# Four graph layers on one core: one set of norm operations on GpSimd in place of two, group 6 copied before the early weights, and a bias in bf16 parts

## The chip, the cores and the metric

The kernel runs on one core of a Trainium2 chip. Its time is the device time of one execution in microseconds (us); lower is better. The engines are TensorE (PE, its weight loads PEld), VectorE (DVE), ScalarE (ACT), GpSimd (POOL) and SyncE (SP), which issues the transfers. TensorE's granted clock is given as a share of its full 2.4 GHz, so 0.5 is 1.2 GHz.

## The reference

```python
x = _layernorm(x + _L0(x, adj, W, b), axis=-1)      # GCN: adj_norm @ standardize(x @ W.T + b)
x = _layernorm(x + _L1(x, adj, H_v), axis=-1)       # softmax over neighbours, scores x @ H_v
x = _layernorm(x + _L2(x, adj, W, B), axis=-1)      # weights that are zero for adj >= 1
h = jax.nn.relu(adj @ x @ gcn_w + gcn_b)            # L3, x is (4096, 128), adj (4096, 4096) of 0 and 1
h = (h - mu) * lax.rsqrt(var + EPS) * ln_g + ln_b
x = _layernorm(x + _mamba(h, ...), axis=-1)         # 256 channels, 16 states, a scan over 4096 rows
```

In `_mamba` the state follows `hst = dAt * hst + dBut` row by row, with `y = sum over 16 states of C * hst`, gated and multiplied by `w_out`. With an adjacency of zeros and ones the third layer adds nothing, so the kernel goes from the second layer's norm to the next one with two constants.

## The kernel before, in words

All rows are handled in NC = 8 groups (chunks) of CH = 512 rows, each of four tiles of 128. Every engine runs its own list of instructions, written out by hand; semaphores are the only tie between them.

**`front()`** does layers 0 and 1. While the adjacency streams in, TensorE transposes it and adds up layer 0 for groups 0 to 6 (`entry`); the last group's products come afterwards, in order of the column group k, and after each column group TensorE turns an earlier result back (`back(k)`). Before `back(k)` can run, ScalarE must have copied that group's sums out of PSUM: that is `turned_out(k)` (L605). `back(k)` (L484) then lets VectorE add the rows and take their statistics (`rows_in(k)`, L773 to L783), GpSimd makes scale and bias of them (L393 to L398), and ScalarE applies them (`norm(k)`, L569). VectorE's `score(k)` (L761) is the product of the normed rows with H_v.

Layer 1 is a softmax over neighbours. Its weights are exp(score - shift). The shift is a bound over the first 16 row tiles' scores, made by a GpSimd reduction over partitions (L401). Weights are made in three sets (`weight(i)`, L612); the first, "early" set covers groups 0 to 3. `weight_columns` (L799 to L803) and `weighted` (L809) multiply the rows by them, and `parts` (ScalarE, L619) and `rest_of` (VectorE, L815, L819) split the products into three bf16 parts in `z2`. With group g of `z2` ready (`e_z`), TensorE runs `neighbours` (L524) on it: first six row tiles over groups 0 to 7, with `back(7)` after group 0, then all other row tiles.

**`fast_mamba()`** does layer 3. A turn t is one state n of one chunk c (t = 16c + n, 128 turns). In a turn ScalarE makes the decays dA (L1776), GpSimd the inputs dBu (`pool_main`, L1818), VectorE the scans (L1865), for both halves of the channels. The product with C is made by VectorE (L1872) or, in eight of the sixteen turns of a chunk (`POOL_C`), by GpSimd two turns later (L1826). TensorE sums the products over the states by an identity matmul (`pe_sum`, L1664). Between them lie the steps that prepare the next chunk, each at a turn given by a table (`PE_STEPS`, `ACT_STEPS`, `DVE_STEPS`): "h" is the projection `relu(ax @ gcn_w + gcn_b)`, whose matmul starts with the bias (L1611, a row of ones times `gbbc`), "hn" its norm, "x0" and "x1" the convolution (L1634), and so on. In chunks 0 to 4 TensorE also multiplies the adjacency for the chunk three ahead (`pe_ax`, L907), in turns 9 to 15 with the rest in turn 0 of the next chunk; ScalarE copies it out (L1685) in turn 1.

The norms need `(var + eps) ** -0.5` and a bias of -mean times that. GpSimd makes both for four tiles with four small operations (`pool_norm`, L1789, L1790, L1792, L1794): for the projection of chunk c + 1 in turn 0 of chunk c, and for the output of chunk c - 1 in turn 14. ScalarE applies the output's norm in `act_out` (L1782) in turn 15, and SyncE stores it in turn 1 of the next chunk.

Of the kernel before, what the change touches and what calls it, by code (L numbers as in the profile page):

```python
# [62 lines left out]
def build(nc, x, adj, W0, b0, Hv, W2, B2, gcn_w, gcn_b, ln_g, ln_b, w_in, conv_w, conv_b, w_xp,  # L63
          w_dt, b_dt, A_log, D_skip, w_out, out):
    with ExitStack() as ctx:
# [40 lines left out]
        mvs = sb("mvs", [P, 4, 2])  # L106
        omv4 = sb("omv4", [P, 4, 2])
        hnb = sb("hnb", [P, 4])
        onb = sb("onb", [P, 4])
        lnc = sb("lnc", [P, 2, 4])  # L110
# [1416 lines left out]
        def fast_mamba(m):  # L1527
# [251 lines left out]
            def act_out(act, c):  # L1779
                act.wait_ge(m["orstd"], c + 1)  # L1780
                for q in range(4):
                    last = nc.scalar.activation(osb[:, q * P:(q + 1) * P], osb[:, q * P:(q + 1) * P], ACT.Identity,  # L1782
                                                scale=mst[:, 3, q:q + 1], bias=onb[:, q:q + 1])
# [2 lines left out]
            def pool_norm(pool, k, mv4, nb, i, ready, powered, done):

                pool.wait_ge(ready, k + 1)
# [319 lines left out]
```

## Time and profile before

| | |
|---|---|
| median of 3 runs | 1180.6 us (1180.17 to 1182.0) |
| profiled execution | 1187.2 us, of it span 1185.2 us |
| TensorE busy | 1032.6 us (87%) |
| VectorE busy | 822.2 us (69%) |
| ScalarE busy | 589.9 us (50%) |
| GpSimd busy | 555.1 us (47%) |
| mean granted TensorE clock | 0.929 |

All times inside the program are those of the profiled execution, counted from its span's start. Layers 0 and 1 lie before 550 us, the scan from about 620 us on.

### The profile page before, as it was taken

How to read it: one execution, taken by the hardware profiler on the slowest of the kernel's cores; microseconds unless marked ns; L12 is line 12 of the kernel's file. 1: busy time of each engine (PE TensorE's matmuls, PEld its weight loads, DVE VectorE, ACT ScalarE, POOL GpSimd, SP SyncE). 2: the span in 40 equal slices, each digit the busy share in tenths (PEclk: the TensorE clock that was granted, in tenths of full speed). 3: DMA queues.
4: the chain of work that ended last, by engine and by line, in shares of the span. 5: the costliest groups of instructions: out<-in, count | busy, mean ns of one | idle time of the engine just before them, and what ended most of it. 6: DMA issues, size and time to landing. Idle time of an engine off the chain costs nothing.

```text
span 1185.2 us, 14517 instructions
## 1 busy us (share of the span) xinstructions
PE 1032.6 (87%) x4822; PEld 521.9 (44%) x4822; DVE 822.2 (69%) x1402; ACT 589.9 (50%) x1206; POOL 555.1 (47%) x551
## 2 busy tenths in 40 slices
PE   4786789999979999999987889999999999687573
PEld 3454455554435555554433343434444343333231
DVE  4768889991176654442017678988978888898984
ACT  3557777880034111111155647666575766666541
POOL 0000000000031000000008889989898998999992
PEclk9676789999989999999997999999999999888887
DMA  8748888970000000000012333433433443444441
GB/s 277 236 143 281 286 287 287 320 243 1 1 1 10 1 1 1 1 1 19 1 47 97 120 114 124 145 116 127 121 139 116 139 135 111 131 142 149 134 128 34
DMA packets 64384, 141.18 MB, mean 119 GB/s; under 512 B 8745, under 2 KB 13617, under 8 KB 64305
## 3 DMA queue, kind: packets, MB, share of 16 engines
q1 hardware_dynamic: 64304, 140.22, 36.0%
q8 instruction: 39, 0.64, 0.2%
q14 instruction: 41, 0.33, 0.1%
HBM read 137.57 MB, written 2.62 MB: 118 GB/s over the span
## 4 chain that ended last, share of the span: by engine, by line
PE 25%; POOL 14%; issue 9%; DVE 2%; ACT 1%; POOLq 0%; ACTq 0%; DVEq 0%
PE bank L1664 10%; PE bank L907 9%; POOL z L1818 6%; POOL z L1826 3%; POOL big L1818 2%; PE bank L1634 2%; POOL big L1826 1%; PE bank L1649 1%; DVE bank L1865 1%; POOL big L1802 1%; PE bank L1640 1%; PE bank L1675 1%; DVE z L1872 1%; POOL mst L1792 1%; PE bank L1614 1%
## 5 line engine op out<-in xcount | busy, mean ns | idle before, releaser
L1818 POOL TENSOR_TENSOR z<-big 128x512 f32<-128x512 f32 x184 | 230.4, 1294 | 11.4 <-PE bank L1664 11.0
L1664 PE MATMUL bank<-z,ident 128*128 128x512 f32 x368 | 189.4, 648 | 40.2 <-DVE z L1872 34.4
L1776 ACT ACTIVATE bank<-big,alog 128x512 f32<-128x512 f32 x256 | 166.5, 685 | 40.1 <-DVE big L1854 24.1
L907 PE MATMUL bank<-big,z 128*128 128x512 fp8e4 x768 | 174.7, 381 | 1.0 <-PEq L312 1.0
L524 PE MATMUL bank<-z,big 128*128 128x388 bf16 x1024 | 169.5, 327 | 0.0
L475 PE MATMUL bank<-big,z 128*128 128x512 fp8e4 x672 | 163.8, 390 | 0.1
L579 ACT ACTIVATE z<-z 128x1024 f32<-128x1024 uint32 x128 | 134.7, 1054 | 41.1 <-DVE q_mem L660 40.9
L1865 DVE TENSOR_TENSOR_SCAN bank<-bank,state,z 128x512 f32<-128x512 f32 x94 | 116.8, 1282 | 42.7 <-POOL z L1818 17.7
L731 DVE CAST big<-bank 128x1024 fp8e4<-128x1024 bf16 x96 | 117.0, 1220 | 32.3 <-PE bank L499 31.0
L1664 PEld LDWEIGHTS bank<-z,ident 128*128 128x128 f32 x368 | 72.8, 204 | 135.1 <-issue 60.2
L524 PEld LDWEIGHTS bank<-z,big 128*128 128x128 fp8e4 x1024 | 99.1, 97 | 69.9
L499 PE MATMUL bank<-ident_bf,q_mem 128*128 128x128 bf16 x1024 | 92.3, 244 | 39.5 <-DVE q_mem L660 39.1
L907 PEld LDWEIGHTS bank<-big,z 128*128 128x128 bf16 x768 | 74.4, 98 | 100.5 <-issue 21.3
L1865 DVE TENSOR_TENSOR_SCAN z<-bank,state,z 128x512 f32<-128x512 f32 x90 | 110.6, 1269 | 11.4 <-issue 5.2
L1826 POOL TENSOR_TENSOR z<-z,big 128x512 f32<-128x512 f32 x90 | 113.6, 1298 | 9.2 <-ACT state L1758 9.1
L389 POOL TENSOR_TENSOR dinv<-deg,neg_half 128x4 f32<-128x4 f32 x8 | 10.8, 1344 | 217.1 <-DVE deg L696 217.1
L499 PEld LDWEIGHTS bank<-ident_bf,q_mem 128*128 128x128 bf16 x1024 | 75.4, 110 | 74.0 <-DVE q_mem L660 57.4
L475 PEld LDWEIGHTS bank<-big,z 128*128 128x128 bf16 x672 | 64.6, 100 | 65.8 <-issue 6.1
L1818 POOL TENSOR_TENSOR big<-big 128x512 f32<-128x512 f32 x72 | 90.6, 1298 | 0.2
L660 DVE TENSOR_SCALAR q_mem<-z 128x1024 bf16<-128x1024 f32 x128 | 85.4, 683 | 3.4 <-PE bank L499 2.5
L1664 PE MATMUL bank<-big,ident 128*128 128x512 f32 x144 | 73.9, 641 | 15.8 <-DVE big L1872 15.8
L409 POOL TENSOR_TENSOR st_b<-miss,neg_half 128x4 f32<-128x4 f32 x8 | 8.1, 1015 | 141.0 <-DVE miss L886 141.0
(210 smaller groups left out, 1280.5 us busy)
## 6 DMA issues: line engine op xcount, KB each, us to landing
z<-in_adj_dram SPq DMA_DIRECT2D x128, 512.0 KB, 4.8
big<-bc_rows SPq DMA_DIRECT2D x256, 256.0 KB, 3.4
out_dram<-q_mem SPq DMA_DIRECT2D x8, 256.0 KB, 2.5
z<-in_L_gnn_conv_w_dram SPq DMA_DIRECT2D x1, 512.0 KB, 3.7
bc_rows<-big SPq DMA_DIRECT2D x8, 64.0 KB, 3.0
win<-in_L_gnn_w_in_dram SPq DMA_DIRECT2D x1, 256.0 KB, 2.6
wout<-in_L_gnn_w_out_dram SPq DMA_DIRECT2D x1, 128.0 KB
big<-in_L_gnn_W_dram SPq DMA_DIRECT2D x1, 64.0 KB, 1.8
```

What stands on the lines that cost most here:

```text
L475: last = nc.tensor.matmul(acc(k)[:, :], z, at8[:, 4 * k:4 * k + 4, jb, :], start=(jb == 0 and part == 0), stop=(jb == T - 1 and part == 2))
L499: last = nc.tensor.transpose(bank[p % 2][:, :].bitcast(BF16)[:, b * P:(b + 1) * P], q01[:, p % 2, b * P:(b + 1) * P], ident_bf[:, :])
L524: last = nc.tensor.matmul(row_bank(r)[:, 0:ZW], at8[:, r, jb, :], z2[:, jb, 0:ZW], start=(jb == 0), stop=(jb == T - 1))
L579: nc.scalar.activation(a, a.bitcast(U32), ACT.Copy, scale=2.0 ** -23, accum_out=miss[:, p:p + 1]).then_inc(bits_sum, 1)
L660: nc.vector.tensor_scalar(q01[:, p % 2, :], a, 1.0, None, ALU.is_equal).then_inc(q_rdy, 1)
L731: nc.vector.tensor_copy(big[:, p * PW:(p + 1) * PW], bank[p % 2][:, :].bitcast(BF16), saturate=False)\
L907: last = nc.tensor.matmul(l3_bank(k)[:, :], z1[:, jb, part * D:(part + 1) * D], at8[:, 4 * k:4 * k + 4, jb, :], start=(i == 0), stop=(i == ...
L1664: nc.tensor.matmul(Y[h][:, :], ident[:, :], w_pairs[pair(t)][h], start=first_of_chunk(t), stop=last_of_chunk(t)).then_inc(m["summed"], 1)
L1776: nc.scalar.activation(decay(t, h)[:, :], own(c)["dt"][h], ACT.Exp, scale=Aneg[:, h, n:n + 1])\
L1818: nc.gpsimd.tensor_tensor(w_pairs[pair(t)][h], own(c)["dtu"][h], bs[t % BUFS], ALU.mult)\
L1826: nc.gpsimd.tensor_tensor(w, w, cs_[s % BUFS], ALU.mult).then_inc(m["prod_p"], 1)
L1865: nc.vector.tensor_tensor_scan(w if is_pool(t) else dA, dA, w, state[:, h, n:n + 1], ALU.mult, ALU.add)\
```

## The change

Three edits, and scratch tiles that share memory for them.

1. `pool_norm` takes a projection h, an output o, or both. Statistics, scales and biases of the two lie beside each other in tiles of eight columns. In turn 0 of chunks 2 to 6 one set of four operations on eight columns serves the projection of the next chunk and the output of the chunk before last; chunk 7's turn 0 has a set for output 5 alone. Outputs 6 and 7 keep sets of their own (turn 14 of chunk 7, and the end). `act_out(c - 2)` moves to turn 4, its store to turn 6.
2. In `front()`, `turned_out(6)` and `norm(5)` stand ahead of `weight(0)` on ScalarE, and `score(5)` ahead of `weight_columns(0)` and `weighted(0)` on VectorE.
3. The bias of "h" is split once into three bf16 parts of 32 rows each (`bias3`), by six VectorE operations at the head of the scan's program. The bias matmul multiplies 96 rows in bf16 by a broadcast column of `sel` in place of one row of f32.

```diff
-                    for k in range(6):
+                    for k in range(7):
                         turned_out(k)
                         if k >= 1:
                             norm(k - 1)
                     weight(0)
-                    turned_out(6)
-                    norm(5)
                     parts(0)
...
                     rows_in(6)
+                    score(5)
                     weight_columns(0)
                     weighted(0)
-                    score(5)
                     rest_of(0)
...
-                    nc.tensor.matmul(PB[:, :], ones_f[0:1, :], gbbc[0:1, :].unsqueeze(1).broadcast_to([1, 4, P]),
-                                     start=True, stop=False)
+                    if k == 0:
+                        pe.wait_ge(m["bias_rdy"], 1)
+                    nc.tensor.matmul(PB[:, :], sel[:, 0:1].broadcast_to([96, P]),
+                                     bias3[:, :].unsqueeze(1).broadcast_to([96, 4, P]), start=True, stop=False)
...
+            def pool_norm(pool, call, h, o):
+
+                lo, hi = (0 if h is not None else 4), (8 if o is not None else 4)
+                if h is not None:
+                    pool.wait_ge(m["hvar"], h + 1)
+                if o is not None:
+                    pool.wait_ge(m["ovar"], o + 1)
+                nc.gpsimd.tensor_tensor(st8[:, 0, lo:hi], mv8[:, lo:hi, 1], lnc[:, 0, lo:hi], ALU.add).then_inc(m["npow"], 1)
+                nc.gpsimd.tensor_tensor(nb8[:, lo:hi], mv8[:, lo:hi, 0], lnc[:, 1, lo:hi], ALU.mult).then_inc(m["npow"], 1)
+                pool.wait_ge(m["npow"], 3 * call + 2)
+                nc.gpsimd.tensor_tensor(st8[:, 1, lo:hi], st8[:, 0, lo:hi], neg_half[:, lo:hi], ALU.pow)\
+                    .then_inc(m["npow"], 1)
+                pool.wait_ge(m["npow"], 3 * call + 3)
+                nc.gpsimd.tensor_tensor(nb8[:, lo:hi], nb8[:, lo:hi], st8[:, 1, lo:hi], ALU.mult).then_inc(m["rstd"], 1)
...
-                        if n == 1 and c >= 2:
+                        if n == 6 and c >= 2:
                             store(c - 2)
...
-                        if n == 15 and c:
+                        if n == 4 and c >= 2:
+                            act_out(act, c - 2)
+                        if n == 15 and c == NC - 1:
                             act_out(act, c - 1)
...
-                        if n == 0 and c + 1 < NC:
-                            pool_norm(pool, c + 1, mvs, hnb, 0, m["hvar"], m["hpow"], m["hrstd"])
+                        if n == 0:
+                            pool_norm(pool, c + 1, c + 1 if c + 1 < NC else None, c - 2 if c >= 2 else None)
                         if n == 15 and c + 1 < NC:
                             pool_dtu(pool, c + 1)
-                        if n == 14 and c:
-                            pool_norm(pool, c - 1, omv4, onb, 2, m["ovar"], m["opow"], m["orstd"])
+                        if n == 14 and c == NC - 1:
+                            pool_norm(pool, NC + 1, None, c - 1)
...
+                    left = osb[0:96, 0:P]
+                    seq(nc.vector.tensor_copy(bias3[:, :], gbbc[0:96, :]))
+                    seq(nc.vector.tensor_tensor(left, gbbc[0:96, :], bias3[:, :], ALU.subtract))
+                    seq(nc.vector.tensor_copy(bias3[32:64, :], left[32:64, :]))
+                    seq(nc.vector.tensor_copy(bias3[64:96, :], left[64:96, :]))
+                    seq(nc.vector.tensor_tensor(left[64:96, :], left[64:96, :], bias3[64:96, :], ALU.subtract))
+                    nc.vector.tensor_copy(bias3[64:96, :], left[64:96, :]).then_inc(m["bias_rdy"], 1)
```

What the change does to the order on the engines is seen at three places. First, ScalarE in `front()`. L605 is `turned_out`, L569 `norm`, L612 `weight`, L619 `parts`. Before:

```order
L569 ACTIVATE xs<-xs,miss,st_b 128x128 x4
L612 ACTIVATE st_a<-srow,shift 128x16
L605 COPY z<-bank 128x512
L569 ACTIVATE xs<-xs,miss,st_b 128x128 x4
L619 CAST z<-z 128x4x128
```

and of the change, where these lines are L571, L614, L607 and L621:

```order
L571 ACTIVATE xs<-xs,miss,st_b 128x128 x4
L607 COPY z<-bank 128x512
L571 ACTIVATE xs<-xs,miss,st_b 128x128 x4
L614 ACTIVATE st_a<-srow,shift 128x16
L621 CAST z<-z 128x4x128
```

The copy of group 6 and the norm of group 5 have moved ahead of the first set of weights.

Second, GpSimd from turn 13 of chunk 5 to turn 0 of chunk 6 (L1802 is the product dt times u for the next chunk). Before:

```order
L1818 TENSOR_TENSOR z<-big 128x512 x2
L1789 TENSOR_TENSOR mst<-omv,lnc 128x4
L1790 TENSOR_TENSOR onb<-omv,lnc 128x4
L1792 TENSOR_TENSOR mst<-mst,neg_half 128x4
L1794 TENSOR_TENSOR onb<-onb,mst 128x4
L1818 TENSOR_TENSOR z<-big 128x512 x2
L1826 TENSOR_TENSOR big<-big 128x512 x2
L1802 TENSOR_TENSOR big<-big 128x512 x2
L1818 TENSOR_TENSOR z<-big 128x512 x2
L1789 TENSOR_TENSOR mst<-mvs,lnc 128x4
```

and of the change (L1825, L1833 and L1809 are the same operations as L1818, L1826 and L1802):

```order
L1825 TENSOR_TENSOR z<-big 128x512 x4
L1833 TENSOR_TENSOR big<-big 128x512 x2
L1809 TENSOR_TENSOR big<-big 128x512 x2
L1825 TENSOR_TENSOR z<-big 128x512 x2
L1795 TENSOR_TENSOR w0T<-mv,lnc 128x8
L1796 TENSOR_TENSOR nb<-mv,lnc 128x8
L1798 TENSOR_TENSOR w0T<-w0T,neg_half 128x8
L1801 TENSOR_TENSOR nb<-nb,w0T 128x8
```

The set between the two products of turns 14 and 15 is gone, and the one of turn 0 has eight columns.

Third, ScalarE in turns 3 to 5 of a chunk (L1709 and L1711 copy z, L1758 and L1760 keep the state's last column, L1712 and L1714 are "x0"). Before:

```order
L1709 COPY big<-bank 128x512
L1776 ACTIVATE bank<-big,alog 128x512 x2
L1758 COPY state<-z 128x1 x2
L1776 ACTIVATE bank<-big,alog 128x512 x2
L1758 COPY state<-z 128x1 x2
L1712 ACTIVATE big<-bank,cb 128x512
```

and of the change:

```order
L1711 COPY big<-bank 128x512
L1778 ACTIVATE bank<-big,alog 128x512 x2
L1760 COPY state<-z 128x1 x2
L1784 ACTIVATE q_mem<-q_mem,nb,w0T 128x128 x4
L1778 ACTIVATE bank<-big,alog 128x512 x2
L1760 COPY state<-z 128x1 x2
L1714 ACTIVATE big<-bank,cb 128x512
```

The four operations of the output's norm now stand between the decays of turn 4 and turn 5.

## Rows read from the trace of the kernel before

**Rows 1.** Stretches: us, busy of PE, PEld, DVE, ACT, POOL, clock, DMA.
```profile
400.00:500.00 100.00, 100.00 (x607) 58.65 (x606) 53.90 (x200) 14.52 (x31) 8.55 (x18) 1.00 0.00 1
...
1050.00:1100.00 50.00, 39.74 (x94) 17.04 (x93) 44.34 (x54) 34.82 (x76) 49.84 (x45) 0.91 0.38 127
```

**Rows 2.** Timeline of TensorE after layer 0: start, us, what, idle before it.
```profile
338.76 2.75 PE L475 MATMUL bank<-big,z 128*128 128x512 fp8e4 x12
347.37 1.12 PE L484 MATMUL bank<-ident,z 128*128 128x128 f32 x4 [5.86 <-ACT z L605]
...
368.37 4.12 PE L524 MATMUL bank<-z,big 128*128 128x388 bf16 x24
...
372.77 52.51 PE L524 MATMUL bank<-z,big 128*128 128x388 bf16 x317
```

**Rows 3.** Stretches of 1 us there; the granted clock is third from last.
```profile
344.00:345.00 1.00, 0.00 (x0) 0.00 (x0) 0.01 (x2) 0.00 (x0) 0.00 (x0) 0.52 0.00 0
350.00:351.00 1.00, 1.00 (x4) 0.41 (x3) 0.90 (x7) 0.00 (x0) 0.00 (x0) 0.56 0.00 0
```

**Rows 4.** Timeline of ScalarE there.
```profile
340.12 1.65 ACT L569 ACTIVATE xs<-xs,miss,st_b 128x128 f32<-128x128 f32 x4 [1.91 <-POOL miss L398]
346.54 0.31 ACT L612 ACTIVATE st_a<-srow,shift 128x16 f32<-128x16 f32 x1 [4.77 <-DVE shift L829]
346.75 0.57 ACT L605 COPY z<-bank 128x512 f32<-128x512 f32 x1
355.32 1.65 ACT L569 ACTIVATE xs<-xs,miss,st_b 128x128 f32<-128x128 f32 x4 [8.00 <-POOL miss L398]
```

**Rows 5.** Timeline of VectorE there.
```profile
352.35 0.69 DVE L809 TENSOR_TENSOR z<-xs,st_a 128x512 f32<-128x512 f32 x1
...
358.95 0.69 DVE L819 TENSOR_TENSOR z<-z 128x512 bf16<-128x512 f32 x1
```

**Rows 6.** Timeline of GpSimd there.
```profile
353.41 0.29 POOL L393 TENSOR_TENSOR st_a<-miss,lnc 128x4 f32<-128x4 f32 x1 [7.17 <-issue]
```

**Rows 7.** Timeline at the head of the scan's program, TensorE and VectorE.
```profile
565.36 1.12 PE L1611 MATMUL bank<-gbbc,ones_f 1*128 1x512 f32 x2
...
561.34 2.20 DVE L2027 TENSOR_TENSOR z<-win,z 128x256 f32<-128x256 f32 x4 [3.81 <-DMA z<-in_L_gnn_conv_w_dram]
```

**Rows 8.** The chain that ended last, in chunk 3: start, us, what.
```profile
866.58 1.98 PE bank L1664 x4
...
893.33 1.05 PE bank L1611 x2
...
895.47 2.59 PE bank L907 x12
...
910.54 2.60 PE bank L907 x12
```

**Rows 9.** Timeline of VectorE in chunks 3 to 5.
```profile
863.43 2.52 DVE L1865 TENSOR_TENSOR_SCAN bank<-bank,state,z 128x512 f32<-128x512 f32 x2 [2.39 <-POOL z L1818]
...
909.28 0.76 DVE L1879 SCALAR_TENSOR_TENSOR bank<-big,dsk,bank 128x512 f32<-128x512 f32 x1 [1.63 <-PE bank L1664]
...
1015.24 2.52 DVE L1865 TENSOR_TENSOR_SCAN z<-bank,state,z 128x512 f32<-128x512 f32 x2 [1.29 <-issue]
```

**Rows 10.** Timeline of GpSimd in chunks 3, 5 and 6.
```profile
847.32 2.50 POOL L1826 TENSOR_TENSOR z<-z,big 128x512 f32<-128x512 f32 x2 [3.59 <-ACT state L1758]
...
1028.55 0.24 POOL L1789 TENSOR_TENSOR mst<-omv,lnc 128x4 f32<-128x4 f32 x1
...
1030.26 2.50 POOL L1818 TENSOR_TENSOR z<-big 128x512 f32<-128x512 f32 x2
...
1059.01 2.54 POOL L1818 TENSOR_TENSOR z<-big 128x512 f32<-128x512 f32 x2
```

**Rows 11.** The chain that ended last, in chunk 6.
```profile
1058.25 1.73 PE bank L1664 x4
```

**Rows 12.** Timeline of ScalarE in turn 5 of chunk 3.
```profile
852.63 1.30 ACT L1776 ACTIVATE bank<-big,alog 128x512 f32<-128x512 f32 x2
```

More of the change, by code:

```diff
@@ L105, in build @@
         mv = sb("mv", [P, 2])
[L106 to L110, printed above, removed]
+        mv8 = sb("mv8", [P, 8, 2])
+        mvs, omv4 = mv8[:, 0:4, :], mv8[:, 4:8, :]
+        nb8 = sb("nb8", [P, 8])
+        hnb, onb = nb8[:, 0:4], nb8[:, 4:8]
+        lnc = sb("lnc", [P, 2, 8])
         mst = sb("mst", [P, 4, 4])
+        st8 = w0T[:, D - 16:D].rearrange("p (a k) -> p a k", a=2)
         ones_f = sb("ones_f", [1, P])
@@ L122, in build @@
         shift = sb("shift", [P, 1])
-        wr = sb("wr", [P, T])
+        wr = w0T[:, D // 2:D // 2 + T]
+        bias3 = w0T[0:96, 0:D // 2].bitcast(BF16)
         bcol = sb("bcol", [P, 1])
@@ L392, in _ @@
                         pool.wait_ge(f_var, k + 1)
-                        nc.gpsimd.tensor_tensor(st_a[:, four], mvk[:, four, 1], lnc[:, 0, :], ALU.add).then_inc(f_pow, 1)
-                        nc.gpsimd.tensor_tensor(nbk[:, four], mvk[:, four, 0], lnc[:, 1, :], ALU.mult).then_inc(f_pow, 1)
+                        nc.gpsimd.tensor_tensor(st_a[:, four], mvk[:, four, 1], lnc[:, 0, 0:4], ALU.add).then_inc(f_pow, 1)
+                        nc.gpsimd.tensor_tensor(nbk[:, four], mvk[:, four, 0], lnc[:, 1, 0:4], ALU.mult).then_inc(f_pow, 1)
                         pool.wait_ge(f_pow, 3 * k + 2)
@@ L409, in _ @@
                         nc.gpsimd.tensor_tensor(st_b[:, four], mvk[:, four, 1], neg_half[:, 0:4], ALU.pow).then_inc(g_pow, 1)
-                        nc.gpsimd.tensor_tensor(nbk[:, four], mvk[:, four, 0], lnc[:, 1, :], ALU.mult).then_inc(g_pow, 1)
+                        nc.gpsimd.tensor_tensor(nbk[:, four], mvk[:, four, 0], lnc[:, 1, 0:4], ALU.mult).then_inc(g_pow, 1)
                         pool.wait_ge(g_pow, 2 * k + 2)
@@ L1691, in act_prep @@
                 elif step == "hn":
-                    act.wait_ge(m["hrstd"], k + 1)
+                    act.wait_ge(m["rstd"], k + 1)
                     for q in range(4):
                         last = nc.scalar.activation(hbuf[:, q * P:(q + 1) * P], hbuf[:, q * P:(q + 1) * P], ACT.Identity,
-                                                    scale=mst[:, 1, q:q + 1], bias=hnb[:, q:q + 1])
+                                                    scale=st8[:, 1, q:q + 1], bias=hnb[:, q:q + 1])
                     last.then_inc(m["hn"], 1)
@@ L1779, in act_out @@
             def act_out(act, c):
[L1780 removed]
+                act.wait_ge(m["rstd"], c + 4)
                 for q in range(4):
                     last = nc.scalar.activation(osb[:, q * P:(q + 1) * P], osb[:, q * P:(q + 1) * P], ACT.Identity,
[L1783 removed]
+                                                scale=st8[:, 1, 4 + q:5 + q], bias=onb[:, q:q + 1])
                 last.then_inc(m["o_rdy"], 1)
[L1786 to L1794 removed]
+            def pool_norm(pool, call, h, o):
[11 more added lines that the diff above has]
+                nc.gpsimd.tensor_tensor(nb8[:, lo:hi], nb8[:, lo:hi], st8[:, 1, lo:hi], ALU.mult).then_inc(m["rstd"], 1)
             def pool_dtu(pool, k):
```

12 lines of the change are left out of this document (3 added, 9 removed).

## Prediction

> **What bounds the kernel now.** I read the busy time by stretches first, then the chain that ended last, then the timelines where the change acts. TensorE has no idle time from the end of layer 0 on: 100.00 of 100.00 us between 400 and 500 [rows 1]. What it loses earlier stays lost, and what it gains there reaches the end of `front()`. Ahead of that stretch it has one long gap: its 12 matmuls from 338.76 are through at about 341.5, and `back(6)` starts at 347.37 after 5.86 us of waiting for ScalarE's copy of group 6 [rows 2]. That copy stands behind the early weights, which waited 4.77 us for the shift [rows 4].
>
> In the scan there are two regimes. In chunks 1 to 4 the chain goes along TensorE: in chunk 3 from 866.58 to 913.14 without a break (910.54 + 2.60) [rows 8], and the bias matmul lies inside. GpSimd waits 3.59 us once in such a chunk, and VectorE 1.63 us at the gate, for TensorE's last sums [rows 9, 10]. From chunk 5 on TensorE has no adjacency left to multiply. GpSimd is busy for 49.84 of 50 us there, TensorE for 39.74 [rows 1].
>
> **Edit 2, group 6 first.** `norm(4)` starts at 340.12 and takes about 1.55 us until the next operation can start, so `turned_out(6)` runs from 341.7 to 342.25 instead of 346.75 to 347.32 [rows 4]. Its input was ready: TensorE had finished column group 6 before the matmuls of 338.76. `back(6)` then starts at 342.3, 5.07 us sooner. From there to the end of layer 0 TensorE needs 21.0 us (347.37 to 368.37) [rows 2]. A part of that ran at half clock: the granted clock was 0.52 from 344 to 345, after 2.5 us of idleness, and still 0.56 from 350 to 351 [rows 3]. The work between 347.37 and about 350.6, 3.2 us, would take 1.6 us at full clock. The 0.8 us of gap that remain should not lower the clock, which held through the first 2.5 us of this one. So layer 0 ends at 342.3 + 19.4 = 361.7, 6.7 us sooner.
>
> What is late next? The early weights now stand behind `norm(5)`, and that waits for GpSimd, which comes back from its reduction only at 353.41; `norm(5)` runs from 355.32 to 356.97 as before [rows 4, 6]. So `weight(0)` moves from 346.54 to 356.95, and `weighted(0)` from 352.35 [rows 5] to 357.3 + 1.2 for the weight columns (five small operations) = 358.5, 6.15 us later. Before, however, the products lay waiting: ScalarE casts them only after `norm(5)`, at 356.9. The new chain is product 0.69, cast 0.6 (as the copy of this size, 0.57 [rows 4]), rest 0.69, cast 0.6 behind group 1's, last rest 0.69, with 0.2 of handovers: group 0 of `z2` is ready at 362.0, against 358.95 + 0.69 = 359.64 [rows 5]. TensorE arrives at 361.7 and waits 0.3. Its 24 matmuls take 3.96 (368.37 to about 372.33) [rows 2] and end at 366.0. `back(7)` needs `turned_out(7)`, which stands on ScalarE behind `norm(6)` and the casts of groups 2 and 3; moved back with the rest these end at 366.0, and the copy at 366.6. After 0.45 of transposes the long stretch starts at 367.05 instead of 372.77. **Gain 5.7 us.** Bounds: 6.7 if neither wait occurs; 4.1 if the clock falls all the same (1.6 less). All later groups of `z2` move 2 to 6 us along with it and are needed 4 us apart, so they add no wait.
>
> **Edit 3, the bias.** The f32 bias takes 1.05 us on the chain [rows 8]. A bf16 matmul of 512 columns is the nearest thing in the trace: 12 of L907 take 2.59, 0.216 each [rows 8]. That saves 0.83. No row has 96 rows in bf16 before an f32 matmul; the f32 bias costs 0.19 over an ordinary f32 matmul of this size (1.73 for two of them, 0.86 each [rows 11]), perhaps a weight load that is not overlapped, and if the new one pays half of that too the saving is 0.75. I take 0.8, with 0.64 and 1.05 as ends. It counts where TensorE is the path: chunk 0's own bias, at 565.36 [rows 7], and those in turn 13 of chunks 0 to 4. The two others (for chunk 1 at the head, for chunk 7 in chunk 5) stand where TensorE waits for others. Six times 0.8 is **4.8 us** (3.8 to 6.3). Each chunk can give it: VectorE's 1.63 at the gate is more than 0.8, and GpSimd has 3.59. The six VectorE operations at the head are each smaller than a quarter of the 2.20 us for four [rows 7]; six take 1.2 to 3.3 us from 557.5, and TensorE asks for the bias at 565.36, nearly 8 us later. They also fit mostly into the 3.81 us in which VectorE waits for conv_w [rows 7]. Cost nothing.
>
> The row prices the f32 bias at 1.05 us. The Trainium skill (FP8 and Floating Point Precision, TensorE Precision Notes) says that true FP32 takes four passes through the array; by pass counts alone the bias would save three quarters of 0.86, which is 0.64, and the sum would be 1.0 us smaller (1171.0). The trace agrees with four passes for ordinary matmuls (0.86 against 0.216) and shows the 0.19 on top for this one.
>
> **Edit 1, the norms.** A set of four operations takes 1.7 us (1028.55 to 1030.26) [rows 10]. There were 16 sets, now there are 11, five of them with eight columns. Bounds for the growth of such a set: nothing, and another 1.7. In chunks 1 to 4 GpSimd's time is not on the chain, and its wait of 3.59 only becomes longer. In chunks 5 to 7, where it is the bound, two sets go (turn 14 of chunks 5 and 6) and one comes (turn 0 of chunk 7): at most 1.7. I expect almost none of it. In chunk 5 VectorE works through from 1015.24 to the gate almost without idle time, and the gate releases TensorE, whose sums end at 1059.98 (1058.25 + 1.73) [rows 9, 11]. GpSimd's second product of the pair from 1059.01 starts half way, at about 1060.2 [rows 10]; it needs that sum. If GpSimd comes 1.7 sooner, it waits here for TensorE. The tie is within 0.3 us. In chunk 6 it saves one set and pays it back in chunk 7. **Gain 0.1 us.** The growth hides in the same slack of about 1.5.
>
> `act_out` in turn 4 puts 1.65 us (the same form of operation as `norm`) [rows 4] ahead of the decay of turn 5, which was made at 852.63 [rows 12]. The scan of turn 5 becomes 0.2 late, "x0" about 0.7, still just in time for TensorE's "x1"; the scan of turn 7 at 863.43 had waited 2.39 for GpSimd [rows 9], which takes this up. Cost nothing, up to 0.3 a chunk. The store in turn 6 finds its data ready.
>
> **Sum.** 5.7 + 4.8 + 0.1 = 10.6 us. The profiled execution of 1187.2 us (span 1185.2 and 2.0 around it) would become 1176.6. It lies 6.6 above the median of the runs shown; I carry the difference over to the median: 1180.6 - 10.6 = **1170.0**.
>
> **Rivals.**
> - *The bias gives only its passes.* 0.64 in each of six places instead of 0.8: 1171.0. The 0.19 more might stay, as a cost of changing the number of rows. Chance 0.14.
> - *GpSimd's saved time arrives.* If VectorE, released sooner in turns 14 and 15, reaches the gate sooner, then the two sets less and one more come through: 1.7 less 0.1 counted, 1168.4. For it: GpSimd's 49.84 of 50. Against it: VectorE without slack before the gate. 0.08.
> - *The weights become the bound.* Should group 0 of `z2` follow `weight(0)` by its full 10.4 us, it is ready at 370.0, the long stretch starts at 374.5, 1.7 later than now, and the time is 1180.6 + 1.7 - 4.9 = 1177.4. Against it: before, the products waited 3 us for ScalarE, which was itself waiting for GpSimd. 0.08.
> - *Slower: the output's norm in turn 4 sits on the path.* If the 1.65 us on ScalarE delay the scans of chunks 2 to 7 in full, that is 9.9; and if TensorE's gap before the sums at 866.58 grows with it in chunks 2 to 4, the clock can fall as at 344 and cost about 2 more in each. 9.9 + 6 - 10.6 = +5.3: 1185.9. It decides as soon as the scan of turn 7 waits for ScalarE instead of GpSimd, for which its decay must come more than those 2.39 us late. 0.05.
> - *As forecast*: 0.65, own range 1167.5 to 1172.5.
>
> **How the numbers follow.** About 0.2% (2.4 us) is what a measurement of this kernel can tell from no change. Below 1178.2 lie the forecast, the first two rivals, and most of the third: faster 0.92. Same 0.04, slower 0.04. The range for 8 in 10 takes in the forecast's own, the second rival and the ends of the terms (front 4.1 to 6.7, bias 3.8 to 6.3) and leaves the last two rivals out: 1166.5 to 1174.5.
>
> **What would show it.** `back(6)` at about 342.3 with a clock of 1.00 through 340 to 350; the first matmul of L524 waiting under 1 us; the long stretch from about 367. The bias on the chain at 0.2 to 0.3 us, and each of chunks 1 to 4 shorter by 0.8. GpSimd waiting about 1.5 us for a sum early in chunk 6, and over 4 us once in chunks 2 to 4. Wrong would be: TensorE waiting several us for `z2`, VectorE waiting for ScalarE in turn 5, or a scan stage that shrinks by much more than 5 us.

## The result

| | before | changed | ratio, 95% interval |
|---|---|---|---|
| median | 1180.17 us (1176.12 to 1182.49, 7 runs) | 1169.55 us (1164.04 to 1181.53, 7 runs) | 0.9904 [0.9879, 0.9929] |
| again, with the experiments | 1180.99 us (1175.0 to 1192.3, 31 runs) | 1169.68 us (1165.53 to 1178.42, 9 runs) | 0.9912 [0.9883, 0.9940] |

Forecast were 1170.0 us and a range of 1166.5 to 1174.5. The first profiled execution of the changed kernel took 1181.53 us, 12 above its own median, and counts as a slow run, the second (1168.52 us) as a fast one, so neither span is compared as a whole: both are read below stage by stage, from marks that lie inside a stage. The ratio is an estimate over all rounds of runs, and the quotient of two medians can differ from it by up to 0.0015. The second measurement was set down beforehand at a ratio of 0.9906, with 0.986 as the rival if the three edits didn't add up; 0.9912 came.

### The profile page after: what moved, and what is told of

Same layout as the page of the kernel before. It is cut to its first block, busy times and chain, and to the rows that moved or that the text cites. A ratio compares the mean times of both kernels' runs of the same rounds, so it can differ in the third digit from the quotient of the medians.

```text
span 1179.7 us, 14493 instructions
## 1 busy us (share of the span) xinstructions
PE 1028.7 (87%) x4814; PEld 523.3 (44%) x4814; DVE 824.7 (70%) x1408; ACT 589.1 (50%) x1206; POOL 551.0 (47%) x531
## 4 chain that ended last, share of the span: by engine, by line
PE 24%; POOL 12%; issue 10%; DVE 4%; ACT 2%; POOLq 0%; ACTq 0%; DVEq 0%
PE bank L1666 9%; PE bank L907 9%; POOL z L1825 5%; POOL z L1833 2%; PE bank L1636 2%; POOL big L1825 2%; POOL big L1833 1%; DVE bank L1872 1%; PE bank L1677 1%; PE bank L1651 1%; POOL big L1809 1%; PE bank L1642 1%; DVE z L1872 1%; ACT bank L1778 1%; POOL w0T L1798 1%
## 5 line engine op out<-in xcount | busy, mean ns | idle before, releaser
L1825 POOL TENSOR_TENSOR z<-big 128x512 f32<-128x512 f32 x184 | 229.1, 1276 | 9.9 <-PE bank L1666 9.5
L907 PE MATMUL bank<-big,z 128*128 128x512 fp8e4 x768 | 175.1, 382 | 1.0 <-PEq L314 1.0
L526 PE MATMUL bank<-z,big 128*128 128x388 bf16 x1024 | 169.5, 327 | 1.1 <-DVE z L819 1.1
L526 PEld LDWEIGHTS bank<-z,big 128*128 128x128 fp8e4 x1024 | 99.1, 97 | 71.1 <-issue 1.4
L1833 POOL TENSOR_TENSOR z<-z,big 128x512 f32<-128x512 f32 x90 | 112.6, 1276 | 11.8 <-ACT state L1760 11.8
L1825 POOL TENSOR_TENSOR big<-big 128x512 f32<-128x512 f32 x72 | 89.8, 1278 | 0.2
```

Source lines behind the costliest of these rows:

```text
L526: last = nc.tensor.matmul(row_bank(r)[:, 0:ZW], at8[:, r, jb, :], z2[:, jb, 0:ZW], start=(jb == 0), stop=(jb == T - 1))
L907: last = nc.tensor.matmul(l3_bank(k)[:, :], z1[:, jb, part * D:(part + 1) * D], at8[:, 4 * k:4 * k + 4, jb, :], start=(i == 0), stop=(i == ...
L1825: nc.gpsimd.tensor_tensor(w_pairs[pair(t)][h], own(c)["dtu"][h], bs[t % BUFS], ALU.mult)\
L1833: nc.gpsimd.tensor_tensor(w, w, cs_[s % BUFS], ALU.mult).then_inc(m["prod_p"], 1)
```

## The profile after

**The front.** ScalarE and TensorE after layer 0, as in [rows 2, 4] (start, us, what, idle before it and what ended it):

```profile
343.84 1.65 ACT L571 ACTIVATE xs<-xs,miss,st_b 128x128 f32<-128x128 f32 x4 [1.91 <-POOL miss L400]
345.40 0.56 ACT L607 COPY z<-bank 128x512 f32<-128x512 f32 x1
359.68 1.65 ACT L571 ACTIVATE xs<-xs,miss,st_b 128x128 f32<-128x128 f32 x4 [13.72 <-POOL miss L400]
```

and TensorE beside it, `back(6)`, `neighbours` over group 0 and `back(7)`:

```profile
346.01 0.66 PE L486 MATMUL bank<-ident,z 128*128 128x128 f32 x4 [0.78 <-ACT z L607]
...
366.56 4.12 PE L526 MATMUL bank<-z,big 128*128 128x388 bf16 x24 [1.09 <-DVE z L819]
370.91 0.66 PE L486 MATMUL bank<-ident,z 128*128 128x128 f32 x4 [0.23 <-ACT z L607]
371.40 0.82 PE L526 MATMUL bank<-z,big 128*128 128x388 bf16 x4
```

The stage starts 3.72 us later here (the adjacency stage ahead of it took longer), so count from `norm(4)`: `back(6)` comes 2.17 us after it instead of 7.25, and the long stretch 27.56 instead of 32.65. The front gained 5.09 us. The granted clock did not fall in these ten microseconds, as the first row below shows (us, busy of PE, PEld, DVE, ACT, POOL, clock, DMA). The second row is the stretch of chunk 6 that stands in [rows 1] for the kernel before: GpSimd still works 49.02 of 50 us there, and TensorE 40.10.

```profile
340.00:350.00 10.00, 8.44 (x43) 3.98 (x42) 7.15 (x41) 4.05 (x10) 1.81 (x5) 1.00 0.01 2
...
1045.00:1095.00 50.00, 40.10 (x92) 16.82 (x91) 44.49 (x53) 35.32 (x77) 49.02 (x40) 0.90 0.45 146
```

GpSimd stands idle twice around the reduction over partitions, once before it and once before the next operation, and the profile shows nothing that it waits for ("issue"). I call these its two stays. They were longer here than in the kernel before, 6.05 and 7.65 us against 5.79 and 7.17 (the second is in [rows 6]), and the early weights now depend on both:

```profile
349.86 0.37 POOL L403 PARTITION_ALL_REDUCE srange<-srange  x1 [6.05 <-issue]
...
357.88 0.19 POOL L395 TENSOR_TENSOR st_a<-miss,lnc 128x4 f32<-128x4 f32 x1 [7.65 <-issue]
```

**The bias.** TensorE in turn 13 of chunk 1, in the kernel before:

```profile
754.32 1.88 PE L1664 MATMUL bank<-big,ident 128*128 128x512 f32 x4
756.13 1.12 PE L1611 MATMUL bank<-gbbc,ones_f 1*128 1x512 f32 x2
757.18 1.16 PE L1614 MATMUL bank<-gw,big 128*128 128x128 f32 x8
758.18 2.75 PE L907 MATMUL bank<-big,z 128*128 128x512 fp8e4 x12
```

and in the changed kernel:

```profile
750.57 1.88 PE L1666 MATMUL bank<-big,ident 128*128 128x512 f32 x4
752.28 0.38 PE L1613 MATMUL bank<-w0T,sel 96*128 96x512 bf16 x1
752.50 1.05 PE L1616 MATMUL bank<-gw,big 128*128 128x128 f32 x8
753.40 2.75 PE L907 MATMUL bank<-big,z 128*128 128x512 fp8e4 x12
```

From one start to the next, the bias took 1.05 and takes 0.22. The sums ahead of it end 0.10 sooner (1.81 and 1.71 to the bias's start), and the eight products behind it 0.10 (1.00 and 0.90). Together 3.86 became 2.83: 1.03 us. Between the convolutions of successive chunks the period went from 68.56 to 67.52 us (four times).

The six VectorE operations that split the bias cost nothing, as VectorE still waits for conv_w behind them:

```profile
556.11 0.22 DVE L2035 CAST w0T<-gbbc 96x128 bf16<-96x128 f32 x1 [6.79 <-PEq L314]
...
557.52 0.22 DVE L2040 CAST w0T<-q_mem 32x128 bf16<-32x128 f32 x1
560.04 1.15 DVE L2043 TENSOR_TENSOR z<-win,z 128x256 f32<-128x256 f32 x2 [2.30 <-DMA z<-in_L_gnn_conv_w_dram]
```

**The norms.** GpSimd from chunk 5 on, as in [rows 10]:

```profile
976.52 2.50 POOL L1833 TENSOR_TENSOR big<-big 128x512 f32<-128x512 f32 x2 [1.92 <-ACT state L1760]
...
1024.10 2.49 POOL L1833 TENSOR_TENSOR big<-big 128x512 f32<-128x512 f32 x2 [0.89 <-ACT state L1760]
...
1032.00 1.64 POOL L1798 TENSOR_TENSOR w0T<-w0T,neg_half 128x8 f32<-128x8 f32 x1
...
1088.82 2.49 POOL L1833 TENSOR_TENSOR z<-z,big 128x512 f32<-128x512 f32 x2 [0.90 <-ACT state L1760]
...
1096.72 1.01 POOL L1798 TENSOR_TENSOR w0T<-w0T,neg_half 128x4 f32<-128x4 f32 x1
```

The power on eight columns takes 1.64 us, on four 1.01; the other three operations stay at 0.20. The new thing is the two waits of 0.9 us in turn 15 of chunks 5 and 6, for ScalarE's copy of the state of turn 13; in the kernel before there was none after that of 3.60 us at 984.43. From that wait to the last product the way is 176.08 us before (984.43 to 1160.51) and 177.04 now (976.52 to 1153.56).

**`act_out` in turn 4** costs nothing. It runs at 846.80 in chunk 3, and the scan of turn 7 waits for GpSimd (2.40 us) as it did before (2.39, [rows 9]):

```profile
857.59 2.52 DVE L1872 TENSOR_TENSOR_SCAN bank<-bank,state,z 128x512 f32<-128x512 f32 x2 [2.40 <-POOL z L1825]
```

## The experiments

Five pieces of the span are used to read all of them: the adjacency stage (to `norm(4)`), the front (to the long stretch of `neighbours`), the head with chunks 0 to 4 (to the first product of "x0" in chunk 5), the last chunks (to the last product on GpSimd), the tail. Differences to before in us, each from one profiled execution; before has 340.12, 32.65, 615.76, 171.98, 24.69.

| kernel | front | head, chunks 0-4 | last chunks | tail | sum of the four | timed ratio |
|---|---|---|---|---|---|---|
| changed | -5.09 | -6.54 | +0.96 | +1.45 | -9.2 | 0.9904 [0.9879, 0.9929] |
| changed, again | -5.86 | -6.23 | +1.75 | +1.42 | -8.9 | 0.9912 [0.9883, 0.9940] |
| front alone | -6.38 | -1.59 | +0.06 | -2.19 | -10.1 | 0.9932 [0.9895, 0.9969] |
| bias alone | -0.16 | -9.07 | +1.07 | -1.88 | -10.0 | 0.9895 [0.9864, 0.9925] |
| norms alone | -0.15 | -0.11 | +0.95 | -1.16 | -0.5 | 1.0006 [0.9974, 1.0039] |
| front and bias | -6.41 | -6.57 | +0.11 | -0.70 | -13.6 | 0.9857 [0.9809, 0.9905] |
| copy first | -6.79 | -0.07 | -0.07 | +0.05 | -6.9 | 0.9946 [0.9918, 0.9974] |
| bias f32, 128 rows | -0.13 | -5.63 | +0.58 | -0.39 | -5.6 | 0.9946 [0.9910, 0.9981] |
| one turn to VectorE | -0.17 | -0.07 | -2.54 | -0.31 | -3.1 | 0.9964 [0.9943, 0.9985] |
| last norm in the gap | -6.13 | -6.03 | +0.90 | -1.45 | -12.7 | 0.9915 [0.9885, 0.9945] |
| combination, one turn | -6.79 | -9.14 | -1.97 | -1.54 | -19.4 | 0.9837 [0.9820, 0.9854] |
| combination, two turns | -6.79 | -9.15 | -4.20 | +0.64 | -19.5 | 0.9831 [0.9812, 0.9850] |

The adjacency stage is left out of the sum: it ended between 328.19 and 343.90 us, with no edit of it in any kernel, and twice differently for the same code (343.84 and 330.54). So a single execution varies here by more than any of the edits gives.

### Each edit alone, and the two that gain

The front alone is edit 2 of the change, the bias alone edit 3, the norms alone edit 1, each with the rest as in the kernel before.

> Edit 2 alone. My theory, from the two traces: TensorE reaches back(6) without its gap of 5.86 us and keeps full clock (6.7 us), but group 0 of z2 comes about 1.1 us after TensorE asks for it and the copy of group 7 0.2 to 0.6 us late, so 5.1 us are gained: ratio 0.9957. Rival 1, the clock falls all the same: 3.5 us, 0.9970. Rival 2, the profile's 5.1 are an accident of its slow adjacency stage, and the weights cost more: under 3 us.

Measured: 1172.33 us against 1180.79, 0.9932 [0.9895, 0.9969]. The front gives 6.38 us, 1.3 more than in the changed kernel's profile. GpSimd's two stays were 5.63 and 6.78 us there, 1.29 shorter together, and TensorE reached `z2` without a wait:

```profile
337.62 0.37 POOL L401 PARTITION_ALL_REDUCE srange<-srange  x1 [5.63 <-issue]
344.77 0.19 POOL L393 TENSOR_TENSOR st_a<-miss,lnc 128x4 f32<-128x4 f32 x1 [6.78 <-issue]
```

TensorE there:

```profile
353.48 4.12 PE L524 MATMUL bank<-z,big 128*128 128x388 bf16 x24
357.80 0.66 PE L484 MATMUL bank<-ident,z 128*128 128x128 f32 x4 [0.19 <-ACT z L605]
358.29 1.98 PE L524 MATMUL bank<-z,big 128*128 128x388 bf16 x11
```

So the gain of edit 2 depends on how long the two stays are in that execution: 12.41 us there and 6.38 of gain, 12.93 in the second profile of the changed kernel (wait 0.32, gain 5.86), 13.70 in the first (wait 1.09, gain 5.09).

> Edit 3 alone. My theory: each f32 bias also holds up the weight load ahead of it and the one behind it, 0.2 us each, and bf16 with 96 rows does neither; 1.05 us in each of six places, 6.3 us in all, ratio 0.9947, and chunks 1 to 4 last 67.5 us each instead of 68.57. Rival, the four passes alone: 0.64 in each, 3.8 us, ratio 0.9968, chunks of 67.9.

Measured: 1170.06 us, 0.9895 [0.9864, 0.9925]: more than expected. Chunks 1 to 4 gave 1.05 to 1.08 each, as expected (the theory's 0.2 us ahead and 0.2 behind are 0.10 each in the rows above; the rest is the product's own). The head and chunk 0 gave 2.17 and 2.64 instead of 1.05 each. The difference of 2.7 us is TensorE's clock, which the section on the clock shows. In the last chunks this kernel lost 1.07 us, and again it is waiting: GpSimd, which had no wait there before, waits 0.39 us in turn 15 of chunk 5 and 0.71 in turn 15 of chunk 6. So such waits come without edit 1 too.

> Edit 1 alone. My theory: nothing gained. In chunks 1 to 4 GpSimd is not the bound; from chunk 5 on it waits about 0.9 us in turn 15 of chunks 5 and 6 for ScalarE's copy of the state, where the removed set of 1.7 us stood, and the power on eight columns takes 1.64 us instead of 1.01. From GpSimd's wait at the head of chunk 5 to its last product it needs 177 us instead of 176: about 1 us slower, ratio 1.0008 (1.000 to 1.002). Rival, the saved sets arrive: two less and one more, 1.6 us faster, ratio 0.9986.

Measured: 1180.50 us, 1.0006 [0.9974, 1.0039]. The time can't tell +1 from 0; the profile shows the same place and size as the changed kernel: 977.84 to 1154.87, 177.03 us, with both waits of 0.9. That the loss is edit 1's rests on this profile.

> Edits 2 and 3 without edit 1. My theory: 5.1 + 6.3 = 11.4 us faster than before, ratio 0.9903, and 1 us faster than the whole change. Rival, the norms give time: this kernel is 1.6 us slower than the whole change, ratio 0.992.

Measured: 1163.95 us (1161.2 to 1166.43, 6 runs), 0.9857 [0.9809, 0.9905]. The two edits add up without loss (front -6.41, then -6.57), and without the norms GpSimd's last way is 176.19 us, with one wait of 0.18. By the median this is 5.6 us faster than the changed kernel, but the intervals overlap (0.9879 to 0.9905). The profiles differ by 4.4 to 4.7 us in sum. 0.85 to 1.6 of it lie in the last chunks, where edit 1 acts; 0.5 to 1.3 lie in the front (GpSimd's stays) and 2.1 in the tail (the clock), and nothing shows that edit 1 makes those: alone it changed neither for the worse.

### Where the front's gain sits

Only the copy is moved:

```diff
-                    weight(0)
                     turned_out(6)
+                    weight(0)
                     norm(5)
```

> The kernel before with one step moved: ScalarE's copy of group 6 in front of the early weights; the norm of group 5 and VectorE's order stay. Theory: what edit 2 gives is the copy alone. Its gain then is that of edit 2 or up to 1.3 us more, since the weights no longer stand behind the norm of group 5, which waits for GpSimd's reload: from the norm of group 4 to the long stretch 26.0 to 26.8 us (32.65 before, 27.56 in the changed kernel, 26.27 with edit 2 alone), ratio about 0.9945. Rival: the order of the norm and of the scores matters too; without it GpSimd or VectorE is late for the second stretch and TensorE waits over 1 us in front of it: 28 us or more, ratio 0.9965 or above.

Measured: 1175.10 us (1173.17 to 1183.98, 11 runs), 0.9946 [0.9918, 0.9974]; `norm(4)` to the long stretch 25.86 us, gain 6.79. The rival falls.

```profile
346.07 0.66 PE L484 MATMUL bank<-ident,z 128*128 128x128 f32 x4 [0.78 <-ACT z L605]
...
365.36 4.13 PE L524 MATMUL bank<-z,big 128*128 128x388 bf16 x24
369.33 0.60 PE L484 MATMUL bank<-ident,z 128*128 128x128 f32 x4
369.76 1.48 PE L524 MATMUL bank<-z,big 128*128 128x388 bf16 x8
```

No wait is left, not even the 0.2 us of `back(7)` for its copy. The casts of group 0 still stand behind `norm(5)` and so behind GpSimd's stays (5.58 and 6.94 here), but `z2` is ready at 362.87, 2.5 us before TensorE asks for it. All three kernels with this order had 25.86. In the profiles the other moves of edit 2 (`norm(5)`, `score(5)`) bring nothing and tie the early weights to GpSimd; the timed ratios (0.9932 for the whole of edit 2, 0.9946 for the copy) can't tell the two apart.

### What the bias's saving is made of

f32 again, but over 128 rows with a constant of 1/128:

```diff
-                    nc.tensor.matmul(PB[:, :], ones_f[0:1, :], gbbc[0:1, :].unsqueeze(1).broadcast_to([1, 4, P]),
-                                     start=True, stop=False)
+                    if k == 0:
+                        pe.wait_ge(m["bias_rdy"], 1)
+                    nc.tensor.matmul(PB[:, :], inv[:, 0:1].broadcast_to([P, P]),
+                                     gbbc[:, :].unsqueeze(1).broadcast_to([P, 4, P]), start=True, stop=False)
...
+                    nc.vector.memset(inv[:, :], 1.0 / P).then_inc(m["bias_rdy"], 1)
```

> The kernel before with the bias product in f32 over 128 rows (a constant of 1/128 against rows that all hold the bias) in place of f32 over 1 row. In the kernel before the pair of products took 2.14 us, with bf16 over 96 rows 1.11 us. Theory: the four passes of f32 over 512 columns make nearly all of the difference, the one row adds the 0.19 us by which the product over 1 row is longer than a f32 one over full rows: the pair takes 1.9 to 2.0 us, and six of them give 1.0 to 1.4 us, ratio 0.9990. Rival: the change between a product over 1 row and one over 128 costs the rest, and f32 over 128 rows takes the pair to 1.5 us: 3.8 us, ratio 0.9967.

Measured: 1173.18 us, 0.9946 [0.9910, 0.9981]. TensorE in turn 13 of chunk 1:

```profile
740.70 1.88 PE L1667 MATMUL bank<-big,ident 128*128 128x512 f32 x4
742.42 1.02 PE L1614 MATMUL bank<-gbbc,w0T 128*128 128x512 f32 x2
743.27 1.05 PE L1617 MATMUL bank<-gw,big 128*128 128x128 f32 x8
744.16 2.75 PE L908 MATMUL bank<-big,z 128*128 128x512 fp8e4 x12
```

The piece that took 3.86 us before and 2.83 in bf16 takes 3.46 here. So 0.40 of the 1.03 us is the price of one row among full ones (0.10 ahead, 0.20 in the product, 0.10 behind), and 0.63 that of f32. Both theories missed the size: bias and products behind it, 2.05 us before from start to start (756.13 to 758.18; the expectation put it at 2.14), were expected at 1.9 to 2.0 or at 1.5, and took 1.74. Over six places 0.4 makes 2.4 to 2.6 us; the rest of the 5.6 in the profile, about 3.1, is again the clock.

The 0.63 us is three quarters of the 0.85 of an f32 product (742.42 to 743.27), within 0.01. The Trainium skill (FP8 and Floating Point Precision, TensorE Precision Notes) gives true FP32 four passes through the array; an estimate by that count is 0.64, and this run agrees.

### GpSimd is the bound at the end

```diff
-                return t % S in POOL_C
+                return t % S in POOL_C and not (t >= (NC - 1) * S and t % S in (6,))
```

> The kernel before with the product of turn 6 of the last chunk given from GpSimd to VectorE (two operations of 1.25 us). Theory: from chunk 5 on GpSimd's queue sets the end, which is why the bias gives nothing there: 2.4 us less from its last wait in chunk 5 to its last product (176.08 us before, 173.7 now), ratio 0.9980. Rival: TensorE or VectorE is as late as GpSimd in the last two chunks; the stretch stays at 175.5 us or more, with new waits on GpSimd's queue behind it, ratio 0.9995 or above.

Measured: 1176.72 us, 0.9964 [0.9943, 0.9985]. From GpSimd's wait to its last product 173.54 us (984.48 to 1158.02), 2.54 less, without a new wait. With GpSimd as the bound there, a shorter product on TensorE has nothing to give after chunk 5's convolution. The time fell by more than the profile accounts for (4.3 us by the medians, 3.1 in the sum); the interval takes in the expected 0.9980.

### The last norm in the gap

```diff
-                            pool_norm(pool, c + 1, c + 1 if c + 1 < NC else None, c - 2 if c >= 2 else None)
+                            if c + 1 < NC:
+                                pool_norm(pool, c + 1, c + 1, c - 2 if c >= 2 else None)
+                        if n == 14 and c == NC - 2:
+                            pool_norm(pool, NC, None, NC - 3)
```

> The changed kernel with GpSimd's last separate norm (output rows of chunk 5) moved from turn 0 of chunk 7 to turn 14 of chunk 6, in front of the wait of turn 15. Theory: edit 1 costs 0.9 us because it saves GpSimd time in chunks 5 and 6, which is spent waiting for ScalarE's state copy at turn 15 (0.89 and 0.90 us), and puts a set of 1.68 us into chunk 7, where nothing waits. Moved into the gap, 0.90 of its 1.68 us are free: the wait of 0.90 is gone and the way from the wait of turn 15 in chunk 4 to the last product is 176.1 us (177.04 in the changed kernel, 176.08 before), 0.9 us less than the changed kernel, ratio about 0.9905. Rival: the state copy follows from GpSimd's own product two turns earlier, moves with it, and the stretch stays at 177.

Measured: 1169.13 us (4 runs), 0.9915 [0.9885, 0.9945], which can't be told from the changed kernel's 0.9912; the stretch is 176.98 us (966.08 to 1143.06), not 176.1 (it begins at GpSimd's wait in turn 3 of chunk 5, which the expectation names wrongly as turn 15 of chunk 4). Read at its pieces, the theory holds for chunk 6 and something else took the gain in chunk 5. GpSimd's timeline:

```profile
966.08 2.50 POOL L1833 TENSOR_TENSOR big<-big 128x512 f32<-128x512 f32 x2 [1.91 <-ACT state L1760]
...
1014.58 2.49 POOL L1833 TENSOR_TENSOR big<-big 128x512 f32<-128x512 f32 x2 [1.80 <-ACT state L1760]
...
1080.02 2.49 POOL L1833 TENSOR_TENSOR z<-z,big 128x512 f32<-128x512 f32 x2
```

The wait in chunk 6 is gone, as expected. That of chunk 5 is 1.80 instead of 0.89, and in the second profile of the unaltered changed kernel, whose stretch is 177.83 us, it is 1.84. Against that one the edit gained 0.85 of the expected 0.9; against the first it gained 0.06. The section on the clock shows what makes the two profiles differ. GpSimd there, in turns 3 and 15 of chunk 5 and turn 15 of chunk 6:

```profile
962.76 2.49 POOL L1833 TENSOR_TENSOR big<-big 128x512 f32<-128x512 f32 x2 [1.90 <-ACT state L1760]
1011.23 2.49 POOL L1833 TENSOR_TENSOR big<-big 128x512 f32<-128x512 f32 x2 [1.84 <-ACT state L1760]
1075.92 2.49 POOL L1833 TENSOR_TENSOR z<-z,big 128x512 f32<-128x512 f32 x2 [0.91 <-ACT state L1760]
```

GpSimd's own work, the stretch less its waits, is 175.1 to 175.3 us in four profiles (177.04 - 1.79, 177.03 - 1.79, 177.83 - 2.75, 176.98 - 1.80) and 176.1 before: edit 1 takes 0.9 us of work away, and 1.8 to 2.75 us of waiting stand in its place.

### The combination

Copy first, bias in bf16, the norms as before, and one turn (6) or two (4 and 8) of the last chunk's products on VectorE:

```diff
-                    weight(0)
                     turned_out(6)
+                    weight(0)
...
-                    nc.tensor.matmul(PB[:, :], ones_f[0:1, :], gbbc[0:1, :].unsqueeze(1).broadcast_to([1, 4, P]),
...
+                    nc.tensor.matmul(PB[:, :], sel[:, 0:1].broadcast_to([96, P]),
...
-                return t % S in POOL_C
+                return t % S in POOL_C and not (t >= (NC - 1) * S and t % S in (6,))
```

> The kernel before with the copy of group 6 first, the bias in bf16, and the product of turn 6 of the last chunk on VectorE; the norms as before. The sum of what each showed alone in its profile: 6.4 to 6.8 (from the norm of group 4 to the long stretch), 1.0 in the head and 5.4 from chunk 0 to the end, 2.5 in the last chunk: 15.5 us of 1180.8, ratio 0.9869. Rival: with the bias shorter, TensorE no longer runs beside GpSimd but ahead, or one of the gains is a difference of TensorE's clock that the next kernel does not keep; then 13 us or less, 0.989 or above.

Measured: 1161.27 us (1159.23 to 1163.5, 5 runs) against 1180.97, 0.9837 [0.9820, 0.9854]. It is clear of the changed kernel. The 4 us beyond the expected 15.5 are in the profile: 2.7 in the head and chunk 0 and 1.5 in the tail, both the clock. In the tail the last sums took 4.87 us on the chain before, 3.55 here, and 2.86 with the bias alone, where they ran at full clock.

> As the kernel with one turn on VectorE, but with the products of turns 4 and 8 of the last chunk on VectorE, so two turns. Theory: GpSimd's queue alone sets the last chunk and each turn taken from it is worth 2.45 us: last product 4.9 us earlier than with none, ratio 0.9850. Rival: VectorE, which was busy 56.7 of the last 64 us of the changed kernel, has 7.3 us free before it is full, and with 5 us more its scans come late; GpSimd waits for them through the state copy and the second turn gives under 1 us, ratio 0.9865 or above.

Measured: 1162.44 us (1157.8 to 1162.93), 0.9831 [0.9812, 0.9850], no different from one turn. GpSimd's last product comes another 2.2 us earlier, but VectorE's is now the last: its ends decide when the last sums run. With one turn, where the product dt times u of chunk 7 starts at 1077.93:

```profile
1137.37 1.27 DVE L1875 TENSOR_TENSOR z<-bank,big 128x512 f32<-128x512 f32 x2
...
1144.59 2.05 PE L1678 MATMUL bank<-wout,big 128*128 128x128 f32 x16 [2.10 <-DVE big L1885]
```

With two, where it starts at 1080.17:

```profile
1138.15 1.26 DVE L1875 TENSOR_TENSOR z<-bank,big 128x512 f32<-128x512 f32 x2
...
1144.68 3.64 PE L1678 MATMUL bank<-wout,big 128*128 128x128 f32 x16 [2.10 <-DVE big L1885]
```

VectorE's last product follows after 59.44 and 57.98 us: 1.5 us of the 2.45 arrive. The 16 matmuls of the output, at half clock in the second, took 1.6 back. The rival named the right engine, but VectorE gave 1.5 us of the second turn and not under 1; the clock in the tail then took it.

## TensorE's clock, the part that no edit aimed at

In turn 0 of chunk 1 TensorE waits 2.2 to 2.4 us for ScalarE. With the same instructions there, the clock falls behind this wait in some profiles and not in others. TensorE in the kernel before:

```profile
702.63 1.12 PE L1620 MATMUL bank<-ident,z 128*128 128x128 f32 x4 [2.35 <-ACT z L1694]
703.54 3.91 PE L907 MATMUL bank<-big,z 128*128 128x512 fp8e4 x12
```

with the bias alone:

```profile
692.47 0.66 PE L1623 MATMUL bank<-ident,z 128*128 128x128 f32 x4 [2.16 <-ACT z L1697]
692.97 2.75 PE L908 MATMUL bank<-big,z 128*128 128x512 fp8e4 x12
```

The granted clock (third from last) within two microseconds behind the gap, before:

```profile
703.00:704.00 1.00, 1.00 (x6) 0.66 (x5) 0.97 (x3) 0.90 (x4) 1.00 (x2) 0.50 0.00 0
```

and with the bias alone:

```profile
694.00:695.00 1.00, 1.00 (x6) 0.48 (x5) 1.00 (x2) 0.00 (x0) 1.00 (x2) 1.00 0.44 143
```

The dip costs 0.46 + 1.16 = 1.6 us on the path. Eight profiles have it (before, both of the changed kernel, the norms alone, front and bias, copy first, one turn to VectorE, the last norm in the gap), five don't (front alone, bias alone, bias over 128 rows, both combinations). In chunk 0 the clock also came back about 2 us sooner in four kernels (the bias alone, the bias over 128 rows, both combinations): 11.3 to 12 us after the first product dt times u, against 13.5 to 14.5 in the nine other profiles, worth 1 us. These two make the 2.7 us by which the bias alone and the combinations outdid their sums; in the 128-row bias they are 3.1 of the 5.6 us of the profile.

Two further places do the same. One is turn 9 of chunk 5, where TensorE ran at half clock in six profiles: the second of the changed kernel, the norm in the gap, and the four kernels just named. In the second profile of the changed kernel, with ScalarE waiting 1.43 us for the dt product behind it:

```profile
989.36 3.40 PE L1666 MATMUL bank<-z,ident 128*128 128x512 f32 x4 [0.89 <-DVE z L1879]
```

and in the first, without such a wait:

```profile
1003.14 1.98 PE L1666 MATMUL bank<-z,ident 128*128 128x512 f32 x4 [0.89 <-DVE z L1879]
```

This goes with the waits in turn 15 of chunk 5 through all thirteen profiles. With edit 1 GpSimd waits 1.80 and 1.84 us there where the clock was halved and 0.89 where it wasn't; without edit 1 it waits 0.39 to 0.61 us where it was halved and not at all where it wasn't. So 0.89 us of that wait is edit 1's, and 0.4 to 0.95 go with the clock. The other place is the tail, 22.5 to 26.1 us long.

Whether the instructions fix a dip or each execution draws it anew isn't shown, since each kernel but one has a single profile. In turn 9 the two profiles of the changed kernel differ, so there the execution has a part. In turn 0 of chunk 1 the profiles speak for the instructions. All four with both the bias in bf16 and `norm(5)` moved have the dip (two of them the changed kernel), and so have all four with neither. The four with a new bias product and `norm(5)` in its old place don't have it, nor does the one with `norm(5)` moved and the old bias (the front alone, whose -1.59 in the table it is). Part of what is put down to the clock may then belong to the edits themselves.

## Why the prediction was right, step by step

- **Front, 5.7 forecast, 5.1 and 5.9 measured.** `back(6)` 5.08 sooner (forecast 5.07), no dip of the clock, 19.46 us of TensorE work to the end of layer 0 (19.4). The first matmul of L526 waited 1.09 us in one profile and 0.32 in the other, forecast 0.3: the step that took GpSimd's return as fixed holds only for some executions. The length of its two stays, 12.4 to 13.7 us, decides. The sum of weights, products and casts behind `norm(5)` was right (6.7 us forecast and measured). The chain that I forecast was that of all of edit 2; the gain itself is the copy's alone.
- **Bias, 4.8 forecast, 6.2 to 6.5 measured in the changed kernel.** The count of six places held; the term for one was mis-sized. I gave it 0.8, with 0.64 and 1.05 as ends, and it is 1.03: the one row costs 0.40 around the product, of which the 0.19 that I saw was a half, and the bf16 product pays none of it. The rival with 0.64 fell. The 0.64 itself is right for the passes (0.63 measured); what it leaves out is the one row.
- **Norms, 0.1 gain forecast, 0.96 and 1.75 lost in the profiles of the changed kernel, 0.95 alone.** The 0.8 more in the second goes with the clock in turn 9 of chunk 5. That GpSimd's saved time wouldn't arrive was right, the place wrong: I had it wait for a sum early in chunk 6, and it works through there (1051.07, 1053.52 and 1055.97 follow without idle time). It waits for ScalarE's copy of the state in turn 15, in chunks 5 and 6. And I had chunk 6's saving pay for chunk 7's set; the saving was waited away, and the set in chunk 7 costs its whole 1.7. The one wait of over 4 us that I forecast for chunks 2 to 4 came as two, 1.68 in turn 15 and 1.92 in turn 3. The growth by eight columns came at 0.63 us a set, between my bounds of nothing and 1.7, but the slack of 1.5 in which I had it hide wasn't where I put it.
- **`act_out` in turn 4**: nothing forecast, nothing found.
- The total of 10.6 to 11.3 us agrees with the forecast 10.6 in part by luck: a bias 1.5 too small and norms 1 to 1.9 too good stood against each other. The tail, which I left out, was 1.4 us longer in both profiles of the changed kernel, by TensorE's clock (the 16 matmuls of the output took 3.6 and 3.7 us on the chain instead of 2.1), and their sums are 8.9 and 9.2 us; the 1.4 to 2.4 us up to the timed gain aren't explained.
- A measurement resolved less than the 0.2% that I gave it: the intervals reach 0.25 and 0.29% to either side.

## What to carry to other kernels

Move the one operation that is waited for, and nothing beside it: in the profiles the copy alone gave 6.8 us, the copy with its neighbours 5.1 to 6.4, by how long GpSimd stood at its reduction. Work taken from the bounding engine counts only if no other engine is due at its next meeting point, so look for the first wait behind it, and for work that is moved across that wait into a stretch without one. Where a single execution varies by more than an edit is worth, cut the span at marks and compare the pieces, and look at the granted clock behind waits such as the 2.2 to 2.4 us here.

## What the runs showed of the hardware

- An f32 product over one row between products over 128 rows costs 0.40 us more than one over 128 rows, half of it before and behind the product itself; bf16 over 96 rows costs nothing beyond its 0.22.
- GpSimd's power on 128 rows takes 1.01 us for 4 columns and 1.64 for 8.
- GpSimd's two stays around one reduction over partitions took 12.4 to 13.7 us together over the profiles, and differed by 0.8 between two of the same code.
- The same wait of 2.2 to 2.4 us on TensorE, in turn 0 of chunk 1, is followed by half clock in eight profiles of thirteen and by full clock in five.
